# Six local-attention layers: the feed-forward in chunks of one batch every four steps, shifts and the floor as reductions, gelu's table load moved

**Profile.** How to read it: one execution, slowest core, us unless ns; L and a number is a source line. 1 busy time by engine, 2 the same in 40 slices (tenths; PEclk the granted TensorE clock), 3 DMA queues, 4 the chain that set the end, 5 groups by cost and what they waited for, 6 DMA issues and landing times. The chain is left out here.

```text
span 3026.1 us, 69362 instructions
## 1 busy us (share of the span) xinstructions
PE 2702.7 (89%) x27218; PEld 1712.9 (57%) x27218; DVE 2111.0 (70%) x4017; ACT 1946.4 (64%) x5223; POOL 1646.9 (54%) x1893
## 2 busy tenths in 40 slices
PE   5996999999999999999999999999699977986995
PEld 2553766666666666666666666666234434542552
DVE  3765888888888888888888888887255345745763
ACT  3444877788877877787778877778323333544343
POOL 0523877777777777777777777776133003300520
PEclk8898999999999999999999999999789987988797
DMA  2001100010001000100010000000000000000000
GB/s 100 2 2 45 47 16 15 15 52 15 16 15 45 22 15 16 45 22 15 15 45 23 14 15 16 23 16 14 7 1 1 1 1 1 2 1 0 1 2 14
DMA packets 35645, 55.64 MB, mean 18 GB/s; under 512 B 7168, under 2 KB 32640, under 8 KB 33792
## 3 DMA queue, kind: packets, MB, share of 16 engines
q1 hardware_dynamic: 35328, 51.29, 5.4%
HBM read 25.05 MB, written 1.05 MB: 9 GB/s over the span
## 5 line engine op out<-in xcount | busy, mean ns | idle before, releaser
L1161 POOL TENSOR_TENSOR l_qk<-l_ta,l_tb 128x256 f32<-128x256 f32 x768 | 541.1, 738 | 324.9 <-DVE l_tb L1232 324.9
L675 POOL TENSOR_SCALAR qmr<-q_all,cf 128x256 fp32r<-128x256 f32 x128 | 116.0, 924 | 675.1 <-SPq L476 346.8
L1177 POOL TENSOR_TENSOR l_qk<-l_qk,l_rn 128x512 f32<-128x512 f32 x384 | 404.6, 1074 | 132.2 <-DVE l_rn L1257 132.2
L1057 ACT ACTIVATE l_pr<-st,l_mn 128x128 f32<-128x128 f32 x1152 | 354.9, 383 | 166.0 <-DVE l_mn L1218 166.0
L707 DVE TENSOR_REDUCE mrow<-ring 128x2 f32<-128x512 f32 x512 | 324.4, 684 | 191.7 <-PE ring L523 183.3
L1168 POOL TENSOR_TENSOR l_pr<-l_pr,l_rs 128x512 f32<-128x512 f32 x384 | 392.0, 1044 | 12.9 <-DVE l_rs L1247 12.9
L660 ACT ACTIVATE pt<-st 128x512 f32<-128x512 f32 x384 | 200.2, 600 | 287.4 <-PE st L558 287.4
L1236 DVE TENSOR_REDUCE l_n<-l_sq 128x8 f32<-128x512 f32 x384 | 249.2, 659 | 24.8 <-ACT l_sq L1066 23.2
L548 PE MATMUL st<-qm,k_all 32*128 32x512 f32 x1024 | 219.6, 663 | 0.0
L1218 DVE TENSOR_REDUCE l_mn<-st 128x4 f32<-128x512 f32 x288 | 188.7, 683 | 31.0 <-PE st L918 30.9
L523 PE MATMUL ring<-ktr,qmr 32*128 32x256 f32 x1024 | 197.0, 393 | 13.9 <-POOL qmr L675 11.4
(11 more groups left out here) (233 smaller groups left out, 6481.4 us busy)
## 6 DMA issues: line engine op xcount, KB each, us to landing
l_vm<-l_v SPq DMA_DIRECT2D x192, 96.0 KB, 2.0
l_wa<-in_wa SPq DMA_DIRECT2D x6, 2048.0 KB, 9.5
l_vm<-l_v SPq DMA_DIRECT2D x192, 32.0 KB, 1.9
l_wf<-in_wf SPq DMA_DIRECT2D x6, 580.5 KB, 4.0
w<-in_w SPq DMA_DIRECT2D x1, 2752.0 KB, 15.6
cf<-in_cf SPq DMA_DIRECT2D x1, 1123.0 KB, 17.6
x<-in_xT SPq DMA_DIRECT2D x1, 1024.0 KB, 4.8
ctxT<-in_ctxT SPq DMA_DIRECT2D x1, 1024.0 KB, 8.2
```

The source lines that it names most:

```text
L1057: ins = act.activation(t.pr[:, u, hh, c, tile, :], bank(g, f"R{hh}", k)[:, x * P:(x + 1) * P], ACT.Exp, scale=-1.0, bias=t.mn[:, u, hh, x: ...
L1161: ins = pool.tensor_tensor(halves[0][:, :, x], halves[1][:, :, x], halves[2][:, :, 1 - x], ALU.add)
L1177: pool.tensor_tensor(part, part, t.rn[:, :, 4 * x:4 * x + 4].unsqueeze(3).broadcast_to([P, 2, 4, LHD]), ALU.mult).then_inc(qk_normed, 1)
```

**Starting point.**

| | value |
|---|---|
| time, median of 3 runs | 3030.14 us (3027.56 to 3031.9) |
| profiled execution, its own time and span | 3027.85 us, 3026.1 us |
| busy share PE, DVE, ACT, POOL | 89%, 70%, 64%, 54% |
| share of the local steps: L1244, once a step | 192 times, 284.2 to 2121.3 us |
| granted TensorE clock, 400 to 2300 us | 0.99 |
| PE records of 128x512 (L880): busy 190.8 us for 384 | mean 619 ns, 0.50 us of busy time each |
| PE records of 128x256 (L984): busy 197.3 us for 768 | mean 379 ns, 0.26 us of busy time each |
| VectorE reduction 128x8 from 128x512 (L1236) | 659 ns |
| table loads of the feed-forward (L1136, L1113) | 24 each, 1283 ns |
| centre, mean square: extra in their steps | steps of 8.92 and 8.93 us |
| step with the down projection | 10.64 us |

**Computes.**

```python
def shift_tokens(t):
    a, s = jnp.split(t, 2, -1)
    s = jnp.pad(s, ((0, 0), (1, 0), (0, 0)))[:, :-1]
    return jnp.concatenate([a, s], -1)
def l2norm(t):
    return t / jnp.maximum(jnp.linalg.norm(t, axis=-1, keepdims=True), 1e-12)
def ffn_layer(x, g, bln, W1, b1, W2, b2):
    mu = x.mean(-1, keepdims=True)
    var = ((x - mu) ** 2).mean(-1, keepdims=True)
    xn = (x - mu) / jnp.sqrt(var + 1e-05) * g + bln
    a, gate = jnp.split(xn @ W1 + b1, 2, -1)          # 2 x 341 columns
    return a * jax.nn.gelu(gate, approximate=False) @ W2 + b2
for i in range(DEPTH):                                 # DEPTH = 6
    x = attn_layer(shift_tokens(x), Wqkv[i], q_scale[i], k_scale[i], Wo[i]) + x   # l2norm of q and k, rotary, window softmax
    x = ffn_layer(shift_tokens(x), ln_g[i], ln_b[i], W1[i], b1[i], W2[i], b2[i]) + x
```

**Modification.**

- A chunk is one batch (256 columns), once every four steps; every tile of the feed-forward is half as wide, and all its operations run twice as often.
- Banks: the centre matmul goes to T0; each pair of matmuls shares one bank, half and half.
- The shift into `xs` and `fs` and the floor of the squared norms are `tensor_reduce` with max, over an axis of length 1, or of length 2 whose second half holds 1e-24.
- The shift into `fs` is split over two steps (lags 3 and 4). Both halves and the gain and bias (lag 7, was 6) stand ahead of `refine` in VectorE's list.
- ScalarE loads gelu's table after the copies of the values and of the sums, not before them.

```diff
     def chunk_at(N, lag):
-        q, at = divmod(N - 2 * GROUPS + 1 - lag, 2 * GROUPS)
-        return q if at == 0 and 0 <= q < BATCHES // 2 else None
+        q, at = divmod(N - GROUPS + 1 - lag, GROUPS)
+        return q if at == 0 and 0 <= q < BATCHES else None
     def ffn_bank(N):
-        return bank(g, "T1", N)
+        return bank(g, "T1", N)[:, 0:SEQ]
+    def center_bank(N):
+        return bank(g, "T0", N)[:, 0:SEQ]
     def pair_banks(N, i):
-        if i == 0:
-            return bank(g, "R0", N + 1), bank(g, "R1", N + 1)
-        if i == 1:
-            return bank(g, "P0", N + 3), bank(g, "P1", N + 3)
-        return bank(g, "T0", N), bank(g, "T1", N)
+        both = (bank(g, "R0", N + 1), bank(g, "P0", N + 3), bank(g, "T0", N))[i]
+        return both[:, 0:SEQ], both[:, SEQ:2 * SEQ]
...
@@ tensor: turn_probs
+                if chunk_at(N, 4) is not None:
+                    pe.wait_ge(center_copied, chunk_at(N, 4) + 1)
                 for tile in range(2):
                     if tile == 1:
                         ffn_bank_read(N)
...
@@ scalar: step
-                if chunk_at(N, 7) is not None:
-                    act.preload_act_table_set(GELU)
                 if N + AHEAD < STEPS:
                     values_to_sbuf(N + AHEAD, N + AHEAD)
                 if 1 <= N <= STEPS:
                     sums_to_sbuf(N - 1, N - 1)
+                if chunk_at(N, 7) is not None:
+                    act.preload_act_table_set(GELU)
                 feed_forward(N)
...
@@ vector: shift, sum_squares, floor_norms
-                dve.tensor_copy(t.xs[0:64, :], g.y[0:64, cols(b, SEQ)])
-                dve.tensor_copy(t.xs[64:P, 1:SEQ], g.y[64:P, bass.ds(b * SEQ, SEQ - 1)]).then_inc(shifted, 1)
+                for dst, src in ((t.xs[0:64, :], g.y[0:64, cols(b, SEQ)]),
+                                 (t.xs[64:P, 1:SEQ], g.y[64:P, bass.ds(b * SEQ, SEQ - 1)])):
+                    ins = dve.tensor_reduce(dst, src.unsqueeze(2), AX.X, ALU.max)
+                ins.then_inc(shifted, 1)
-                dve.tensor_reduce(t.n2[:, j, :], heads(t.sq[:, j, :]), AX.X, ALU.add).then_inc(sq_reduced, 1)
+                dve.tensor_reduce(t.sums[:, j, :, 0], heads(t.sq[:, j, :]), AX.X, ALU.add).then_inc(sq_reduced, 1)
-                dve.tensor_scalar(t.n2[:, :, :], t.n2[:, :, :], 1e-24, None, ALU.max).then_inc(n2_ready, 1)
+                dve.tensor_reduce(t.n2[:, :, :], t.sums[:, :, :, :], AX.X, ALU.max).then_inc(n2_ready, 1)
...
@@ vector: shift_chunk
-                dve.wait_ge(y_added, 2 * q + 2)
-                src = g.y[:, cols(q % 4)].rearrange("p (b s) -> p b s", b=2)
-                dst = t.fs[:, :].rearrange("p (b s) -> p b s", b=2)
-                dve.tensor_copy(dst[0:64], src[0:64])
-                dve.tensor_copy(dst[64:P, :, 1:SEQ], src[64:P, :, 0:SEQ - 1]).then_inc(f_shifted, 1)
+                src = g.y[:, cols(q % NB, SEQ)]
+                dst = t.fs[:, :]
+                if chunk_at(N, 3) is not None:
+                    dve.wait_ge(y_added, q + 1)
+                    dst, src = dst[0:64], src[0:64]
+                else:
+                    dst, src = dst[64:P, 1:SEQ], src[64:P, 0:SEQ - 1]
+                dve.tensor_reduce(dst, src.unsqueeze(len(src.shape)), AX.X, ALU.max).then_inc(f_shifted, 1)
...
@@ vector: step
+                feed_forward(N, ((3, shift_chunk), (4, shift_chunk), (7, gain_and_bias)))
                 if 0 <= N + AHEAD < STEPS:
                     refine(N + AHEAD)
-                feed_forward(N)
+                feed_forward(N, ((7, gates), (8, update)))
```

More of the change, by code:

```diff
@@ L856, in _ @@
                 if k == 11 and d:
-                    sp.wait_ge(updated, 4 * d)
+                    sp.wait_ge(updated, NB * d)
                     sp.dma_start(t.wf[:, :], g.a["wf"][:, cols(d, D_ALL - D_W1)]).then_inc(wf_loaded, 16)
@@ L936, in ffn_bank_read @@
             def ffn_bank_read(N):
-                if chunk_at(N, 4) is not None:
-                    pe.wait_ge(center_copied, chunk_at(N, 4) + 1)
                 if chunk_at(N, 5) is not None:
@@ L988, in center @@
             def center(N, q):
-                pe.wait_ge(f_shifted, q + 1)
-                pe.matmul(ffn_bank(N), g.f("center"), t.fs[:, :], start=True, stop=True).then_inc(centered, 1)
+                pe.wait_ge(f_shifted, 2 * q + 2)
+                pe.matmul(center_bank(N), g.f("center"), t.fs[:, :], start=True, stop=True).then_inc(centered, 1)
             def mean_square(N, q):
@@ L1099, in copy_centered @@
                 act.wait_ge(centered, q + 1)
-                act.activation(t.fc[:, :], ffn_bank(N), ACT.Copy).then_inc(center_copied, 1)
+                act.activation(t.fc[:, :], center_bank(N), ACT.Copy).then_inc(center_copied, 1)
             def inverse_root(N, q):
@@ L1210, in shift @@
                 if s >= NB:
-                    dve.wait_ge(updated, 4 * (s // NB - 1) + b // 2 + 1)
-                dve.tensor_copy(t.xs[0:64, :], g.y[0:64, cols(b, SEQ)])
-                dve.tensor_copy(t.xs[64:P, 1:SEQ], g.y[64:P, bass.ds(b * SEQ, SEQ - 1)]).then_inc(shifted, 1)
+                    dve.wait_ge(updated, s - NB + 1)
+                for dst, src in ((t.xs[0:64, :], g.y[0:64, cols(b, SEQ)]),
+                                 (t.xs[64:P, 1:SEQ], g.y[64:P, bass.ds(b * SEQ, SEQ - 1)])):
+                    ins = dve.tensor_reduce(dst, src.unsqueeze(2), AX.X, ALU.max)
+                ins.then_inc(shifted, 1)
             def minima(N, k):
@@ L1264, in shift_chunk @@
             def shift_chunk(N, q):
-                dve.wait_ge(y_added, 2 * q + 2)
-                src = g.y[:, cols(q % 4)].rearrange("p (b s) -> p b s", b=2)
-                dst = t.fs[:, :].rearrange("p (b s) -> p b s", b=2)
-                dve.tensor_copy(dst[0:64], src[0:64])
-                dve.tensor_copy(dst[64:P, :, 1:SEQ], src[64:P, :, 0:SEQ - 1]).then_inc(f_shifted, 1)
+                src = g.y[:, cols(q % NB, SEQ)]
[6 more added lines that the diff above has]
+                dve.tensor_reduce(dst, src.unsqueeze(len(src.shape)), AX.X, ALU.max).then_inc(f_shifted, 1)
             def gain_and_bias(N, q):
-                dve.wait_ge(wf_loaded, 16 * (q // 4) + 16)
+                dve.wait_ge(wf_loaded, 16 * (q // NB) + 16)
                 dve.wait_ge(scaled, q + 1)
@@ L1284, in update, with feed_forward @@
                 dve.wait_ge(sum_filled, q + 1)
-                ys = g.y[:, cols(q % 4)]
+                ys = g.y[:, cols(q % NB, SEQ)]
                 dve.scalar_tensor_tensor(out=ys, in0=ffn_bank(N), scalar=b2, in1=ys,
                                          op0=ALU.add, op1=ALU.add).then_inc(updated, 1)
-            def feed_forward(N):
-                for lag, work in ((3, shift_chunk), (6, gain_and_bias), (7, gates), (8, update)):
+            def feed_forward(N, parts):
+                for lag, work in parts:
                     if chunk_at(N, lag) is not None:
@@ L1339, in __init__ @@
         self.n2 = tmp("l_n2", [P, 2, 8], F32)
+        self.sums = tmp("l_sums", [P, 2, 8, 2], F32)
         self.lnv = tmp("l_lnv", [P, 2, 8], F32)
@@ L1353, in __init__ @@
         self.o = tmp("l_o", [P, 2, SEQ], F32)
[L1354 to L1360, removed]
+        self.fs = tmp("f_fs", [P, SEQ], F32)
+        self.fc = tmp("f_fc", [P, SEQ], F32)
+        self.fsq = tmp("f_fsq", [P, SEQ], F32)
+        self.frs = tmp("f_frs", [P, SEQ], F32)
+        self.xn = tmp("f_xn", [P, SEQ], F32)
+        self.gl = tmp("f_gl", [P, FFC, SEQ], F32)
+        self.h = tmp("f_h", [P, FFC, SEQ], F32)
 def local_transformer(g, tmp):
@@ L1373, in _ @@
         def _(dve):
+            dve.memset(t.sums[:, :, :, :], 1e-24)
             dve.memset(t.xs[:, :], 0.0)
```

**Effect.** Run time went down by 2.4%.

The changed kernel takes 2959.91 us (median of 6 runs, 2955.63 to 2963.63), the kernel before, beside it, 3032.93 us: a ratio of 0.976, 95% interval 0.9748 to 0.9773, or 2.4% less. The profiled execution spans 2957.9 us.

A forecast was written before the change was run, and what follows sets the result against it. A step was taken as a loop through ScalarE, waiting on TensorE and VectorE; 3.1 us less per chunk x 24 = 74 us, plus some 5 us of drain, made 79, of which 65 were taken: 2965 us, 2930 to 3005.

The forecast's parts named there:

- the bound: Local steps: a loop through score rows, minima, exponentials, copies; plain step 7.87 us, feed-forward's extra 14.7 us becoming about 11.6.
- the gelu step: Step with the gelus: 6.5 us over a plain one before; halved, about 3.2 us, twice 6.4, no gain.
- centre, mean square, down and lateness: TensorE's other feed-forward work per chunk from 4.9 to about 4.4 us; VectorE's lateness at minima from about 3.3 to 0.8.
- what the floor's time is worth: VectorE's floor of 16 elements, 525 ns, counted in its lateness at the minima; estimated 0.2 us as a reduction.
- The rival: Halved gelu steps 5 us over plain, reductions no faster than copies: 3.6 + 2.5 us more, about 3095 us; slower, chance 0.09.

**Why the prediction was right, and which of its steps missed.**

**The time.** Forecast were 2965 us, 2930 to 3005, from 3030; measured were 2959.91 us against 3032.93, 73 us or 2.4% less. The sum of the forecast was 79 us less, of which 65 were taken.

**The main cause** is that VectorE no longer comes late to the minima of the score rows, on which the next step's exponentials wait. In eight steps, the steps with a shift took 3.3 us more than plain ones before (9.71, 8.82 and 8.36 us against 7.87) and now take none. All else in the loop got 0.5 us longer. It came about in three parts:

- With the copies and the floor made reductions and nothing halved the kernel took 2982.31 us against 3028.12, 46 us less. The lateness fell from 3.3 to 1.9 us in eight steps. The step with the gelus became 0.54 us shorter for another reason, told below.
- Gelu's table load moved behind the two copies gave a further 7 us (2975.75 us).
- The halved chunk with its order gave the last 19 us by the ratios, of which the shorter drain is 8. The last 1.9 us of lateness went, because the feed-forward's shift now falls into steps whose minima wait for TensorE in any case (VectorE sits idle 0.4 and 0.6 us before them). The second gelu step in eight and the other halved pieces took 1.4 us of it back.

**Right: the bound.** The prediction read the local steps as a loop through score rows, minima, exponentials and copies, with 14.7 us of feed-forward on top of eight plain steps of 7.87 us. After, plain steps still take 7.87 us, and the extra of eight steps is 74.90 - 8 x 7.87 = 11.9 us where 11.6 was forecast.

**Right in its number: the gelu step.** Forecast were 3.2 us over a plain step, twice, so no gain against the one of 6.5 us; measured were 11.28 - 7.87 = 3.4, twice 6.8. The second pair of 1.28 us table loads takes back what halved matmuls, gelus and gates give. But this compares with a step that the reductions and the late load had not yet shortened. With both of them and nothing halved it takes 13.54 us, 5.7 over a plain one, so the halving itself costs 1.15 us in eight steps here. With gelu's table loaded early in the halved kernel the two gelu steps were 2 x 4.0 = 8.0 us over plain ones (11.85 us each), and the kernel took 2981.43 us.

**Right in its sum, off in its parts: centre, mean square, down and lateness.** The feed-forward's mean, its mean square and the projection down were forecast at 4.4 us in eight steps, less than the 4.9 before; measured were 2 x (0.63 + 1.92) = 5.1, so halving them gave nothing. The lateness, forecast to stay at 0.8 us, went to nothing. The two misses cancel, and that is luck. The forecast also gave the whole fall of the lateness to the reductions, which alone make 1.4 of the 3.3 us; the other 1.9 came with the halving and its order.

**Wrong: what the floor's time is worth.** The prediction counted the floor of 16 elements under the squared norms, 525 ns, with the lateness. As a reduction it takes 186 ns, yet the steps without feed-forward work are not shorter: the next operation with two SBUF inputs took 666 ns instead of 327 and ends when GpSimd's scaling of the probabilities ends. The floor matters in the gelu step, in two ways. Before, ScalarE waited 0.57 us for it there, with gelu's table load and the value copy behind, for which TensorE's second pair of feed-forward matmuls waits; that is the 0.54 us of the step. In the changed kernel the normalisation's gain and bias stand right behind it. With the floor alone put back, the changed kernel took 2993.23 us, 33 more, because the gain then fell into GpSimd's next multiplication, took 0.87 us instead of 0.40 and held TensorE's first pair for 1.14 us.

**The rival was understated.** The strongest way to slower, reductions that run no faster than the copies, was priced at 3095 us. With copies and the old floor under halved chunks the kernel took 3117.01 us. The forecast for that case had gelu steps 5 us over a plain one; they were 4.3 us over, or 6.0 where TensorE's 1.45 us of idle was followed by a granted clock of 0.50, at which its twelve records of feed-forward matmuls took 4.5 us and not 2.9.

**What stays open.** With reductions and the old order the halving alone was 25 us slower (3000.87 against 2975.75 us), having lost 34 us at the layer boundaries, where the gain comes before the layer's weights have landed; with copies it was not run by itself. No run separates the floor from the two shifts, so their shares of the 46 us are read from the steps. Why the clock fell after 33 of 45 like idle times and not after the 12 others is not shown.

The rule behind the lateness is stated by the Trainium skill, in SBUF — State Buffer, section "Who interferes with whom": `tensor_reduce` never contends for the port pair that VectorE shares with GpSimd, while copies and `tensor_scalar` in their two-port modes and operations with two SBUF inputs do. The traces agree: the floor as a reduction took 185 to 188 ns in all 192 steps, as a `tensor_scalar` 175 to 741. That TensorE's clock is held down by default and that activity releases it is stated by the Trainium skill in TensorE: Matmul & The Clock Gate, section "What's actually happening". The traces agree in two kernels: with the copies under halved chunks the granted clock fell to 0.50 after TensorE had stood idle for 1.45 us, and with the old order at the five layer boundaries while it stood idle for 4.4 to 5.1 us.

**What to carry to other kernels.**

Where VectorE and GpSimd both work from SBUF, read each VectorE operation's shortest and longest duration: one of 16 elements that takes 175 ns here and 741 ns there is being held, and recasting it as a reduction frees it, though what it gains counts only if the next operation is not held to the same end, or if another engine waits for this one. A reduction is not faster by itself: a copy of 64x255 that was not held took 0.29 us here, the same shift as a reduction 0.41, and a held copy 1.20. Before you split a stage into halves, count the costs that do not halve (here 2 x 1.28 us of table loads) and everything held that will now be held twice: the same split and order were worth about 19 us with reductions, and with copies the kernel was 89 us slower than before. Look also at which step a held operation falls into: in one that TensorE ends in any case it costs nothing. When a stage is moved earlier, look at what it reads from memory: with the gain and bias one step earlier the kernel took 41 us more, most of it for weights that had not landed.

**What the hardware showed beyond the expected.**

- A VectorE operation can be held by GpSimd and shorten the next one by the same amount, or push it into the next hold: with the floor at 0.73 us the gain and bias behind it took 0.87 us, with the floor at 0.19 us they took 0.40.
- With copies under halved chunks TensorE, which had been busy for 5.70 of the 6.06 us before at a granted clock of 1.00, stood idle for 1.45 us in each of 45 gelu steps. In 33 of them the granted clock then fell to 0.50 during the feed-forward matmuls, and the step took 13.8 to 13.9 us; in the 12 others it stayed at 1.00 and the step took 12.2. The fall added 1.7 us to a step, more than the idle itself.
